# Nineteen more units of zero products at three places in TensorE's order, in an eight-core two-layer attention and expert kernel

### Which function is being tuned?

```python
x = x + L0_xattn(ctx, ctx, layernorm(x))          # one head of 256: softmax(q k^T / 16) v, output projection
# L0_ffn, g = 32 tokens of a group, 32 experts x 4 sets
logits = einsum('bntd,des->bntes', grouped, Wc) + bc + tie
perm = (logits == max(logits, over tokens))
inner = relu(einsum('bnesd,esdf->bnesf', einsum('bntd,bntes->bnesd', grouped, perm), W1) + b1)
x = x + einsum('bnesd,bntes->bntd', einsum('bnesf,esdf->bnesd', inner, W2) + b2, perm)
x = x + L1_xattn(layernorm(x), ctx)               # 16 heads, 8 kv heads, ternary weights, 8-bit rows
# L1_ffn: base + the one low-rank product picked by a router over normalised proj and sim
res = x @ W.T + lw[top1] * (x @ Wd[top1].T) @ Wu[top1].T
```

### Which lines change?

Three keep stages are put into TensorE's order, and nothing else differs: `keep.0.12` (three four-byte products) ahead of `router_fold`, `keep.1.3` (three bfloat16 products) between `hidden.0.1` and `choice_T.3`, and `keep.3.4` (one four-byte product) between `results.0.3` and `hidden.1.1`. The rest of the printed diff is the rewrapping of the lines.

```diff
 PE_ORDER = """
...
-    keep.1.4 attended.0 probs_T.1 values.1 keep.0.4 router_fold keep.0.4 ctx_T.2
+    keep.1.4 attended.0 probs_T.1 values.1 keep.0.4 keep.0.12 router_fold keep.0.4 ctx_T.2
...
-    logits.3 choice_T.2 hidden.0.1 choice_T.3 gather.2 hidden_T.0.0 gather.3 hidden_T.0.1
+    logits.3 choice_T.2 hidden.0.1 keep.1.3 choice_T.3 gather.2 hidden_T.0.0 gather.3 hidden_T.0.1
-    results.0.0 hidden.1.0 results.0.1 results.0.2 results.0.3 hidden.1.1 hidden_T.1.0
+    results.0.0 hidden.1.0 results.0.1 results.0.2 results.0.3 keep.3.4 hidden.1.1 hidden_T.1.0
...
```

More of the change, by code:

```diff
@@ L73 @@
     fold_qk ctx_T.0 keep.1.4 ctx_T.1 x_T.0 x_T.1 keep.3.4 queries.0 queries.1 scores.0 fold_vo scores.1 values.0 fold_bias tern_total probs_T.0
-    keep.1.4 attended.0 probs_T.1 values.1 keep.0.4 router_fold keep.0.4 ctx_T.2 ctx_T.3 attended.1 x_T.2 x_T.3 queries.2 queries.3 centre x1_T.0
-    x1_T.1 scores.2 scores.3 logits.0 logits.1 b2_order probs_T.2 values.2 probs_T.3 choice_T.0 values.3 choice_T.1 attended.2 attended.3 gather.0
-    gather.1 keep.2.1 x1_T.2 hidden.0.0 logits.2 x1_T.3 logits.3 choice_T.2 hidden.0.1 choice_T.3 gather.2 hidden_T.0.0 gather.3 hidden_T.0.1
@@ L77 @@
[L77 to L84, removed]
+    keep.1.4 attended.0 probs_T.1 values.1 keep.0.4 keep.0.12 router_fold keep.0.4 ctx_T.2 ctx_T.3 attended.1 x_T.2 x_T.3 queries.2 queries.3 centre
@@ new lines @@
+    x1_T.0 x1_T.1 scores.2 scores.3 logits.0 logits.1 b2_order probs_T.2 values.2 probs_T.3 choice_T.0 values.3 choice_T.1 attended.2 attended.3
+    gather.0 gather.1 keep.2.1 x1_T.2 hidden.0.0 logits.2 x1_T.3 logits.3 choice_T.2 hidden.0.1 keep.1.3 choice_T.3 gather.2 hidden_T.0.0 gather.3
+    hidden_T.0.1 results.0.0 hidden.1.0 results.0.1 results.0.2 results.0.3 keep.3.4 hidden.1.1 hidden_T.1.0 c_T.0 c_T.1 hidden_T.1.1 results.1.0
+    results.1.1 scatter.0 results.1.2 c_kv.0 results.1.3 scatter.1 c_kT.0 c_T.2 c_T.3 c_kv.1 rounded_T.0 q_project.0 c_kv.2 scatter.2 scatter.3
@@ new lines @@
+    rounded_T.1 c_kT.1 q_T.0 keep.7.2 q_project.1 c_kv.3 c_kT.2 scores0.0 keep.1.7 q_T.1 scores1.0 rounded_T.2 rounded_T.3 c_kT.3 scores0.1
+    q_project.2 keep.2.4 q_project.3 max_T.0 keep.0.3 scores1.1 keep.0.1 weights0.0 q_T.2 q_T.3 scores0.2 max_T.1 weights1.0 weights0.1 scores1.2
+    scores0.3 weighted.0 keep.4.1 weights1.1 max_T.2 scores1.3 weights0.2 heads_T.0 weighted.1 max_T.3 weights1.2 heads_T.1 weights0.3 keep.0.2
+    weighted.2 keep.0.1 weights1.3 heads_T.2 keep.0.8 weighted.3 keep.0.5 heads_T.3 keep.0.9 o_rounded_T.0 o_rounded_T.1 keep.2.2 o_rounded_T.2
@@ L85 @@
+    o_project.0 o_project.1 o_project.2 x3_T.0 x3_T.1 keep.0.8 o_rounded_T.3 joint.0 x3_T.2 o_project.3 joint.1 joint.2 x3_T.3 base.0 joint.3 base.1
+    base.3 base.2 down_T.0 down_T.1 up.0 down_T.2 down_T.3 up.1 up.2 up.3
 """
```

### What does the profiler show before the change?

How to read it: one execution, slowest core, us unless ns; L and a number is a source line. 1 busy time by engine, 2 the same in 40 slices (tenths; PEclk the granted TensorE clock), 3 DMA queues, 4 the chain that set the end, 5 groups by cost and what they waited for, 6 DMA issues and landing times.

```text
span 113.1 us, 2985 instructions; the slowest of 8 cores (111.4 to 113.1 us)
## 1 busy us (share of the span) xinstructions
PE 101.3 (90%) x1084; PEld 71.3 (63%) x1084; DVE 79.0 (70%) x252; ACT 62.3 (55%) x171; POOL 48.5 (43%) x131
## 2 busy tenths in 40 slices
PE   6959999949999988999999979899889998899990
PEld 4657887537898476767774445666556565379750
DVE  2042179687669667974487878999689769788861
ACT  4003313303985562561422798999989985854630
POOL 6805047853365239570000887750011337436600
PEclk9999999995999999999999999999999999999995
DMA  2999799999999997003361650000000000000014
GB/s 46 253 271 314 145 224 296 381 336 345 327 255 329 340 420 293 12 6 84 108 185 51 180 146 0 3 6 0 0 6 0 0 6 0 0 0 0 9 41 144
DMA packets 6780, 15.73 MB, mean 139 GB/s; under 512 B 927, under 2 KB 5102, under 8 KB 5742
## 3 DMA queue, kind: packets, MB, share of 16 engines
q1 hardware_dynamic: 6622, 15.53, 44.8%
q10 hardware_dynamic: 144, 0.00, 0.1%
HBM read 12.91 MB, written 0.52 MB: 119 GB/s over the span
## 4 chain that ended last, share of the span: by engine, by line
PE 41%; DVE 22%; DMA 9%; SPq 7%; ACT 6%; POOL 5%; issue 5%; POOLq 1%; DVEq 0%; ACTq 0%
SPq L373 7%; DMA wqk<-in_wqk 5%; DMA chosen<-staged 4%; DVE mx L1342 4%; PE bank_B L491 4%; PE bank_A L560 3%; PE bank_A L386 3%; PE bank_A L500 3%; PE bank_A L402 2%; PE bank_B L560 2%; PE bank_B L516 2%; PE bank_B L645 2%; PE bank_B L416 2%; DVE ob L1368 2%; ACT chosen L803 2%
## 5 line engine op out<-in xcount | busy, mean ns | idle before, releaser
L402 PE MATMUL bank_A<-idle 128*128 128x256 f32 x28 | 8.4, 402 | 0.0
L776 ACT ACTIVATE arena<-bank_A 128x256 f32<-128x256 f32 x4 | 1.5, 383 | 12.1 <-PE bank_A L386 12.0
L386 PE MATMUL bank_A<-ident,arena 128*128 128x128 f32 x32 | 6.5, 305 | 1.1 <-ACT arena L748 0.5
L386 PEld LDWEIGHTS bank_A<-ident,arena 128*128 128x128 f32 x32 | 3.9, 151 | 4.1 <-ACT arena L748 1.8
L946 POOL TENSOR_SCALAR x_rms<-f_mv 128x1 f32<-128x1 f32 x4 | 1.0, 260 | 12.3 <-DVE f_mv L1116 12.1
L1342 DVE TENSOR_REDUCE mx<-bank_A 128x4 f32<-128x512 f32 x8 | 5.5, 684 | 0.8 <-PE bank_A L645 0.8
L1342 DVE TENSOR_REDUCE mx<-bank_B 128x4 f32<-128x512 f32 x8 | 5.4, 684 | 0.9 <-PE bank_B L645 0.9
L396 PE MATMUL bank_B<-idle 128*128 128x256 bf16 x24 | 4.6, 380 | 1.0 <-DVE idle L1101 1.0
L874 ACT ACTIVATE arena<-bank_B,factor 128x512 f32<-128x512 f32 x8 | 5.3, 687 | 0.3 <-PE bank_B L673 0.2
L874 ACT ACTIVATE arena<-bank_A,factor 128x512 f32<-128x512 f32 x8 | 5.4, 688 | 0.1
L402 PEld LDWEIGHTS bank_A<-idle 128*128 128x128 f32 x28 | 4.6, 192 | 0.8 <-issue 0.4
(11 more groups left out here) (263 smaller groups left out, 336.3 us busy)
## 6 DMA issues: line engine op xcount, KB each, us to landing
w<-in_w SPq DMA_DIRECT2D x8, 1024.0 KB, 20.1
chosen<-wvo_in SPq DMA_DIRECT2D x8, 128.0 KB, 2.4
chosen<-staged SPq DMA_DIRECT2D x8, 128.0 KB, 2.4
tern_in<-in_tern SPq DMA_DIRECT2D x1, 768.0 KB, 8.0
b<-in_b SPq DMA_DIRECT2D x5, 128.0 KB, 17.4
wqk<-in_wqk SPq DMA_DIRECT2D x1, 512.0 KB, 6.0
x<-in_x SPq DMA_DIRECT2D x4, 128.0 KB, 5.7
ctx<-in_ctx SPq DMA_DIRECT2D x4, 128.0 KB, 8.3
```

The source lines that it names most:

```text
L386: mm = pe.transpose(bank[:, c * P:(c + 1) * P], t[:, c * P:(c + 1) * P], w.ident[:])
L402: pe.matmul(bank[:, 0:D], zeros, zeros.unsqueeze(1).to_broadcast([P, DC, P]), start=True, stop=True)
```

### What were the times without the change?

| what | before |
|---|---|
| median of 3 runs | 115.98 us (115.21 to 116.88) |
| profiled execution, own time | 114.94 us |
| its span (core 1, the slowest) | 113.1 us |
| spans of cores 0, 1, 2, 3 | 111.7, 113.1, 111.4, 112.7 us |
| spans of cores 4, 5, 6, 7 | 112.5, 112.6, 112.8, 112.9 us |
| granted TensorE clock, cores 0 to 3 | 0.986, 0.974, 0.989, 0.977 |
| granted TensorE clock, cores 4 to 7 | 0.997, 0.998, 0.996, 0.996 |
| TensorE (PE) busy, core 1 | 101.3 us (90%), 1084 matmul instructions |
| VectorE (DVE) busy, core 1 | 79.0 us (70%) |
| ScalarE (ACT) busy, core 1 | 62.3 us (55%) |
| share of the chain that ended last | PE 41%, DVE 22%, DMA 9%, SPq 7%, ACT 6% |

### What happened to the run time?

Change in run time: -0.64%.

| | before | after |
|---|---|---|
| median | 116.27 us (20 runs, 114.97 to 125.1) | 115.11 us (20 runs, 114.59 to 115.67) |
| ratio after to before | | 0.9936 (95% interval 0.9909 to 0.9963) |
| profiled execution: own time, slowest span | 114.94 us, 113.1 us | 114.61 us, 112.8 us |
| spans of the eight cores | 111.4 to 113.1 us | 112.1 to 112.8 us |
| TensorE busy, matmul instructions | 101.3 us, 1084 | 102.3 us, 1095 |

What follows compares the result with a forecast made beforehand. Where the change acts, the path was taken to run first through VectorE and GpSimd, TensorE waiting. Minus 0.2 to minus 1.3 us for the clock, plus 0.4, gave about minus 0.2 in the median: 115.7 us, range 114.8 to 116.7.

Steps and rivals of the forecast that it cites:

- The wait at the fold holds the three products for nothing, and the clock stays up.: Ahead of router_fold: three four-byte products, 1.35 us, fit in TensorE's 1.9 us wait; the fall of the clock goes.
- Three 16-bit products on the path cost 0.32 us.: Between hidden.0.1 and choice_T.3, which starts with no wait on core 1: three 256-column products add about 0.32 us per core.
- The product ahead of hidden.1.1 costs 0.45 us of TensorE and about 0.1 at the end.: Ahead of hidden.1.1: adds 0.45 us to TensorE, but the path goes through the shuffle, so about 0.1 counted.
- The cores without a fall end at 112.5 to 112.9 us, so the slowest core gains at most 0.2 to 0.3 us.: At the end: cores 4 to 7 finish beside core 1's 113.1 us, limiting this execution's gain to 0.2 to 0.3 us.
- the 1.3 us that it allowed for other executions: Clock gain on core 1: 1.7 us of TensorE's work given back, 1.3 counted as reaching its end; more where slowest falls.

Runs made afterwards that it cites:

- another variant: Kernel before plus the three four-byte products ahead of router_fold, with 24 warm-up products of 256 columns made into 12 of 512; ratio 0.990, mean 115.6 us.

### Why was the prediction right, and the step that was mis-sized?

The change puts zero products into TensorE's order at three places: three four-byte ones ahead of router_fold, three 16-bit ones ahead of the last choice's transposition, and one four-byte one ahead of hidden.1.1. The forecast was 115.7 us, within 2%, and the time came out at 115.11 us, ratio 0.9936 (0.9909 to 0.9963), inside the range of 114.8 to 116.7.

**The main cause of the outcome** is two things together. The products at the fold keep TensorE's clock up, and with the product ahead of hidden.1.1 the late cores are gone that otherwise eat that gain. The fold stage alone left the time as it was (1.003, 0.998 to 1.008), though it took cores with a mean clock under 0.98 from 59 of 152 to 5 of 80 and the median core from 112.5 to 111.65 us. With the product ahead of hidden.1.1 beside it the gain was there (0.987, 0.981 to 0.993), as large as that of the full change timed beside it (0.987, 0.980 to 0.993). These two were timed on another chip than the fold stage alone, where the kernel before was 1.1 us slower, so their ratios and the 1.003 are not on one scale; the mean times are 115.8 us for the fold stage alone, 115.3 for the two together, and 115.1 and 115.25 for the full change.

Step by step:

- **The wait at the fold holds the three products for nothing, and the clock stays up.** Right. They were put at 1.35 us in a wait of 1.9, leaving 0.55; the wait left was 0.6 us. No core of 160 had a mean clock under 0.98 after, and making the same wait 0.4 us longer made more falls (39 of 64 cores under 0.98, against 59 of 152) and 0.85% more time. A fall was worth 1.2 us on its core; 1.3 had been counted.
- **Three 16-bit products on the path cost 0.32 us.** Right in size by the trace (0.33 us); alone they measured 1.001 (0.996 to 1.006).
- **The product ahead of hidden.1.1 costs 0.45 us of TensorE and about 0.1 at the end.** The sign of its effect on the slowest core was wrong. It costs TensorE 0.63 us in the chain and about 0.75 from the first of the experts' results to the last, and the chain, which had gone through the shuffle's issue, now goes through it: alone it raised the median core by 0.3 us. Yet without it the fold stage gained nothing: of the cores at a clock of 0.98 or more, 12 of 75 were at 113.5 us or more with the fold stage alone, and 6 of 160 with the full change; and of all cores, 5 of 80 were under 0.98 with the fold stage alone and none of 160 with the full change.
- **The cores without a fall end at 112.5 to 112.9 us, so the slowest core gains at most 0.2 to 0.3 us.** This is the step that was mis-sized. It took one execution's spans for those of all. Over 19 executions the slowest core of the kernel before was at 113.7 us on average, and 0.74 us were gained instead of about 0.2. By that step alone, with 0.4 us of cost against it, the change would have made the kernel 0.1 to 0.2 us slower; the forecast came out on the right side by the 1.3 us that it allowed for other executions.

What makes a core late at full clock was not in the prediction at all. TensorE's instructions come in transfers of 16,384 bytes on a queue of their own, and one of them starts at about the time when the first shuffle lands. Where it starts first, the shuffle's last completion, a packet of 4 bytes, can be held up: on one core it landed at 60.15 us when all others had landed by 58.19, with the instruction transfer from 58.04 to 59.24 in between, and the 128 KB took 4.43 us instead of 2.36. On two more cores eight packets of 1,024 bytes waited as well, and the same 128 KB took 3.52 and 4.11 us; on all three the held-up packets started within 0.005 us of the transfer's end. With the fold stage alone, which adds 12 instructions ahead of it, the transfer started before the landing on 7 of 8 cores, with 2 held up, against 2 of 8 and none before; with the later product, which delays TensorE, on none of 8. When only the start of the kernel was changed, to 24 instructions fewer with the same columns, and no delay was added, the transfer came after the landing on 8 of 8 cores, and no full-clock core of 35 reached 113.5 us (12 of 75 with the fold stage alone). Its mean time was 115.6 us, though, against 115.8, as the clock had fallen on 5 of 40 cores: the tail was gone and the gain was not yet there. The Trainium skill, Runtime: NRT & Kernel Launch, Instruction fetch mechanics, says that the sequencer fetches its instructions in 16 KiB blocks of 256 through a DMA queue of its own, at a cost that is mostly hidden; the trace agrees on the size, and TensorE was not seen to stall for its instructions, but the neighbour's completion came 1.1 to 2.0 us late, and TensorE then waited for the shuffle (1.8 us on the first of the three cores). The Trainium skill, DMA: Bandwidth & Descriptors, Queues, rings and completion order, says that a semaphore's increment lands only after every earlier write of the same DMA engine, across its queues; that fits the one late completion of 4 bytes.

What stays open: that the held-up packets and the instruction transfer share a DMA engine is argued from their times, as the records name no engine. What places the transfer is known only roughly: it moved by more instructions than were put in. That the late cores at full clock are cores with a held-up completion is inferred, as none of the 12 was traced, and the full change still had 6 late ones of 160. Why no clock falls with the late product is open too; less idle time at the wait for the second shuffle is a candidate (one core of another variant waited 1.8 us there and its clock then fell to 0.50), and its share of the gain was not measured by itself. That the kernel is better without the three 16-bit products is likely by the trace (0.33 us) and not shown by a time.

### What carries over to other kernels?

The time of a program on many cores is that of its slowest core: look at the spans of many executions, and ask what makes a core late, before a saving seen on one core is counted. Filling a wait of TensorE with idle products costs nothing while they fit, but adding instructions also moves the places where its instructions are fetched; look at the instruction queue's transfers beside any DMA whose completion is waited for. And try such fillers one by one and in pairs: here none of the three alone gained, and two of them together did.

### What did the runs show of the hardware that was not expected?

- An instruction transfer of 16,384 bytes took 0.9 to 2.2 us and, started before a shuffle's last landing, held up that landing by 1.1 to 2.0 us on 3 of the 11 cores where the two overlapped.
- The same wait ahead of router_fold (1.9 us on all eight cores before) was followed by a fall of the clock from 1.00 to 0.50, which is from 2.4 to 1.2 GHz, on some cores and not on others of one execution. With 0.6 us of wait left there was no fall behind it on any of the 40 traced cores that had the fold stage; with 2.3 us it fell on five of eight, to 7.9 us at worst for the stretch from router_fold to centre, which takes 5.1 us without a fall. The Trainium skill, TensorE: Matmul & The Clock Gate, names these two clocks as its idle and busy states; the traces show both.
